# A four-layer graph network on one core: edge network on eight banks, lookups spread over three stages

**Profile.** How to read it: one execution, slowest core, us unless ns; L and a number is a source line. 1 busy time by engine, 2 the same in 40 slices (tenths; PEclk the granted TensorE clock), 3 DMA queues, 4 the chain that set the end, 5 groups by cost and what they waited for, 6 DMA issues and landing times. The chain is left out here.

```text
span 3800.3 us, 50385 instructions
## 1 busy us (share of the span) xinstructions
PE 2973.1 (78%) x13792; PEld 2097.3 (55%) x13793; DVE 2509.2 (66%) x6721; ACT 1770.8 (47%) x4660; POOL 2108.8 (55%) x1808
## 2 busy tenths in 40 slices
PE   4999999999998896884674567869878869982984
PEld 3666666666666664553453334535545549971552
DVE  5888788888888988998893345543336650028884
ACT  3666666666666660010673334432225533320885
POOL 4666666666664330000786776537767747750676
PEclk9888888888888888997887788875655556765555
DMA  2444455444457774442773223335547655531441
GB/s 89 141 142 143 142 142 143 140 143 142 142 151 226 225 210 135 129 132 73 197 205 83 73 73 108 91 90 161 161 135 202 200 145 157 163 104 41 142 150 63
DMA packets 800947, 525.92 MB, mean 138 GB/s; under 512 B 53672, under 2 KB 758673, under 8 KB 800596
## 3 DMA queue, kind: packets, MB, share of 16 engines
q1 hardware_dynamic: 742294, 460.29, 39.8%
q0 software_dynamic: 51200, 49.58, 6.8%
q10 hardware_dynamic: 7200, 13.14, 1.1%
HBM read 355.40 MB, written 210.09 MB: 149 GB/s over the span
## 5 line engine op out<-in xcount | busy, mean ns | idle before, releaser
L752 POOL TENSOR_TENSOR rows_u<-rows_x,c_b_p 125x1024 f32<-125x1024 f32 (+1 forms) x125 | 295.0, 2360 | 347.9 <-DMA rows_x<-in_x 328.3
L872 PE MATMUL rows_psO<-row_out,rows_x1T 128*125 128x130 f32 (+1 forms) x2000 | 445.9, 310 | 8.1 <-DVE rows_out L1005 7.7
L873 PE MATMUL rows_psO<-hidden_out,rows_hT 128*125 128x130 f32 (+1 forms) x2000 | 440.5, 307 | 0.0
L872 PEld LDWEIGHTS rows_psO<-row_out,rows_x1T 128*125 128x125 f32 (+1 forms) x2000 | 370.6, 224 | 91.1 <-issue 90.2
L873 PEld LDWEIGHTS rows_psO<-hidden_out,rows_hT 128*125 128x125 f32 (+1 forms) x2000 | 356.1, 221 | 0.0
L978 PE MATMUL rows_psO<-mix,rows_mixT 16*125 16x390 f32 (+1 forms) x750 | 283.1, 514 | 87.2 <-DVE rows_mixT L962 86.8
L855 PE MATMUL rows_psT<-rows_x1T,hidden_in 128*128 128x500 f32 (+1 forms) x500 | 301.5, 689 | 8.4 <-ACT rows_x1T L849 8.1
L2179 POOL DMA_INDIRECT out<-b_out,out_ix x200 | 199.5, 998 | 184.8 <-ACT b_out L2168 125.1
L978 PEld LDWEIGHTS rows_psO<-mix,rows_mixT 16*125 16x125 f32 (+1 forms) x750 | 137.4, 195 | 267.1 <-DVE rows_mixT L962 184.7
L508 POOL DMA_INDIRECT l_src<-d,found x200 | 212.2, 1061 | 125.8 <-DMA l_src<-s 68.2
L1712 PEld LDWEIGHTS conv_psA<-c_L_gnn_W,conv_agg 128*128 128x128 f32 x800 | 170.9, 315 | 184.5 <-DVE conv_agg L1767 109.3
(11 more groups left out here) (353 smaller groups left out, 7521.0 us busy)
## 6 DMA issues: line engine op xcount, KB each, us to landing
rows_x<-in_x SPq DMA_DIRECT2D x100, 500.0 KB
out<-rows_out SPq DMA_DIRECT2D x100, 500.0 KB
s<-rows_x SPq DMA_DIRECT2D x50, 512.0 KB, 4.7
b_x<-d SPq DMA_DIRECT2D x100, 256.0 KB
h_dst<-in_dst_ext ACTq DMA_DIRECT2D x50, 256.5 KB, 3.8
s<-rows_ends SPq DMA_DIRECT2D x50, 256.0 KB, 3.0
d<-rows_ends SPq DMA_DIRECT2D x50, 256.0 KB, 3.0
rows_x<-s SPq DMA_DIRECT2D x25, 512.0 KB
```

What stands on the lines that cost most here:

```text
L752: pool.tensor_tensor(self.u[0:P, b], self.x[0:P, b], self.k.c["b_p"][0:P, 0:D].unsqueeze(1).to_broadcast([P, UT, D]), ALU.add).then_inc(se ...
L872: pe.matmul(self.tile(u, t), self.x1T[:, b, h, at:at + P], self.k.row_out[:], start=(t == lo), stop=False, skip_group_check=True)
L873: last = pe.matmul(self.tile(u, t), self.hT[:, b, h, at:at + P], self.k.hidden_out[:], start=False, stop=(t == hi - 1), skip_group_check=True)
```

**Timings so far.**

| | before |
|---|---|
| median of three runs | 3809.21 us (3793.65 to 3818.19) |
| profiled execution, its own time | 3802.07 us |
| span of the profile | 3800.3 us |
| busy: TensorE (PE), VectorE, ScalarE, GpSimd | 2973.1, 2509.2, 1770.8, 2108.8 us |
| granted TensorE clock, mean of the span | 0.767 of full speed |

**Reference program.**

```python
# layer 0
scores = jnp.sum(q[dst] * k[src], axis=1) / sqrt(d)
alpha = segment_softmax(scores, dst)
agg = segment_sum(v[src] * alpha[:, None], dst)
x = layernorm(x + relu(agg @ Wp.T + bp + x))
# layer 1
m = relu(concatenate([x[src], x[dst]], axis=1) @ W_edge + b_edge)
rst = (1 + eps) * x + segment_sum(m, dst)
x = layernorm(x + (relu(rst @ W1 + b1) @ W2 + b2))
```

**Modification.** The edge network gets a pair of banks for each of its four products (`psD`, `psS`, `psM`, `psZ`), and its work on a pair is spread over one more turn: turned, mixed, deep, late. z is no longer copied out of PSUM: ScalarE squares it and VectorE scales it from the bank, one chunk at a time. The source rows get six buffers. Of the lookups 20 go into `softmax0`, 144 into `attention0_sum`, and 36 into `edge_mlp`, 2 a turn. In `attention0_sum` the bias is added by a matmul of a row of ones with the bias's row, in place of GpSimd's addition. The core of the diff, with the new turns of the edge network's engines in the order SyncE, GpSimd, TensorE, ScalarE, VectorE:

```diff
-FOUND_EARLY = 100
+FOUND_SOFT, FOUND_SUM, FOUND_TURN = 20, 144, 2
+SRC_BUFS = 6
...
@@ softmax0 @@
+        @block.gpsimd
+        def _(pool):
+            for n in range(FOUND_SOFT):
+                find_places(pool, k, n).then_inc(s["found"], 16)
+            pool.wait_ge(s["found"], 16 * FOUND_SOFT)
...
@@ attention0_sum @@
-            places = iter(range(FOUND_EARLY))
-
-            def turn(loading, gathering, front, back, older):
-                for b in (0, 1):
-                    if front:
-                        j = front.buf(b)
-                        pool.wait_ge(s["loaded_x"][j], 16 * uses(front))
-                        wait_count(pool, s["agg_ready"], front.before().at(b))
-                        pool.tensor_tensor(biased[:, j], x[:, j], c["b_p"][:].unsqueeze(1).to_broadcast([D, T, D]), ALU.add).then_inc(s["biased_ready"], 1)
-                for n in islice(places, FOUND_EARLY // pairs):
-                    find_places(pool, k, n).then_inc(s["found"], 16)
-            unrolled_turns(pairs, turn)
-            pool.wait_ge(s["found"], 16 * FOUND_EARLY)
+            for n in range(FOUND_SOFT, FOUND_SOFT + FOUND_SUM):
+                find_places(pool, k, n).then_inc(s["found"], 16)
+            pool.wait_ge(s["found"], 16 * FOUND_SUM)
...
-                        pe.wait_ge(s["biased_ready"], back.at(b))
-                        pe.matmul(psA[b][:], c["identity"][:], flat(biased, j), start=True, stop=False, skip_group_check=True)
+                        pe.wait_ge(s["loaded_x"][j], 16 * uses(back))
+                        pe.matmul(psA[b][:], c["identity"][:], flat(x, j), start=True, stop=False, skip_group_check=True)
+                        pe.matmul(psA[b][:], c["ones"][0:1, :], c["b_p"][0:1, :].unsqueeze(1).to_broadcast([1, T, D]), start=False, stop=False, skip_group_check=True)
...
+                        dve.wait_ge(s["loaded_x"][j], 16 * uses(back))
...
@@ edge_mlp @@
+        src = sb("src", [D, SRC_BUFS, T, D])
+        dst, x2 = (sb(n, [D, BUFS, T, D]) for n in ("dst", "x2"))
+        dstheld, neigh, srcT, biased = (sb(n, [D, BUFS, CH]) for n in ("dstheld", "neigh", "srcT", "biased"))
+        message, rst, hT = (sb(n, [D, 2, CH]) for n in ("message", "rst", "hT"))
+        square = sb("square", [D, 2, T, D])
...
+        psD, psS, psM, psZ = bank("psD"), bank("psS"), bank("psM"), bank("psZ")
...
+        def all_turns(turn):
+
+            def pair(t):
+                return Pair(t // 2, t % 2) if 0 <= t < pairs else None
+            for t in range(pairs + 3):
+                turn(*(pair(t + ahead) for ahead in (3, 2, 1, 0, -1, -2, -3)))
...
+            def turn(early, loading, gathering, turned, mixed, deep, late):
+                for b in (0, 1):
+                    if early:
+                        sp.wait_ge(s["srcT_ready"], turned.at(b))
+                        load_src(early, b)
                 for b in (0, 1):
                     if loading:
+                        sp.wait_ge(s["dstT_ready"], turned.at(b))
+                        load_dst(loading, b)
+                for b in (0, 1):
+                    if late:
+                        sp.wait_ge(s["x2_ready"], late.at(b))
+                        sp.dma_start(chunk(k.d[2], late.n(b)), x2[:, late.buf(b)]).then_inc(s["stored"][late.buf(b)], 16)
...
+            done = FOUND_SOFT + FOUND_SUM
+            places = iter(range(done, k.tiles))
             for b in (0, 1):
                 gather(Pair(0, 0), b)
+
+            def turn(early, loading, gathering, turned, mixed, deep, late):
+                for n in islice(places, FOUND_TURN):
+                    find_places(pool, k, n).then_inc(s["found"], 16)
+                for b in (0, 1):
+                    if gathering:
+                        wait_count(pool, s["found"], 16 * ((gathering.n(b) + 1) * T - done))
+                        gather(gathering, b)
...
+            def turn(early, loading, gathering, turned, mixed, deep, late):
+                for b in (0, 1):
+                    if turned:
+                        j = src_buf(turned, b)
+                        wait_count(pe, s["srcT_kept"], turned.n(b) - 1)
+                        pe.wait_ge(s["gathered"][j], 16 * T * src_uses(turned, b))
                         for t in range(T):
+                            last = pe.transpose(psS[b][:, t * D:(t + 1) * D], src[:, j, t], c["identity"][:])
+                        last.then_inc(s["srcT_ready"], 1)
+                for b in (0, 1):
+                    if turned:
+                        j = turned.buf(b)
+                        wait_count(pe, s["dstheld_ready"], turned.n(b) - 1)
+                        pe.wait_ge(s["loaded_d"][j], 16 * uses(turned))
+                        for t in range(T):
+                            last = pe.transpose(psD[b][:, t * D:(t + 1) * D], dst[:, j, t], c["identity"][:])
                         last.then_inc(s["dstT_ready"], 1)
                 for b in (0, 1):
+                    if mixed:
+                        pe.wait_ge(s["dstheld_ready"], mixed.at(b))
+                        wait_count(pe, s["relu_ready"], mixed.n(b) - 1)
+                        pe.matmul(psM[b][:], c["L1_Wb"][:], dstheld[:, mixed.buf(b)], start=True, stop=False)
+                        pe.wait_ge(s["srcT_kept"], mixed.at(b))
+                        pe.matmul(psM[b][:], c["L1_Wa"][:], srcT[:, mixed.buf(b)], start=False, stop=True).then_inc(s["message_ready"], 1)
+                for b in (0, 1):
+                    if deep:
+                        pe.wait_ge(s["rst_ready"], deep.at(b))
+                        wait_count(pe, s["x2_ready"], deep.n(b) - 1)
+                        pe.matmul(psZ[b][:], c["L1_gnn_W1"][:], rst[:, b], start=True, stop=True).then_inc(s["hidden_ready"], 1)
+                for b in (0, 1):
+                    if deep:
+                        pe.wait_ge(s["hT_ready"], deep.at(b))
+                        pe.wait_ge(s["biased_ready"], deep.at(b))
                         for t in range(T):
                             at = slice(t * D, (t + 1) * D)
+                            pe.matmul(psZ[b][:, at], biased[:, deep.buf(b), at], c["identity"][:], start=(t == 0), stop=False, skip_group_check=True)
+                            last = pe.matmul(psZ[b][:, at], hT[:, b, at], k.hidden_out[:, 0:D], start=False, stop=(t == T - 1), skip_group_check=True)
                         last.then_inc(s["z_ready"], 1)
+            all_turns(turn)
 
         @block.scalar
         def _(act):
+            def turn(early, loading, gathering, turned, mixed, deep, late):
+                if late:
+                    act.wait_ge(s["size_ready"], turn_of(late))
                     act.activation(sd[:], size[:], ACT.Sqrt, bias=k.eps_ln[:, 0:1], scale=1.0 / D).then_inc(s["root_ready"], 1)
+                for b in (0, 1):
+                    if turned:
+                        act.wait_ge(s["srcT_ready"], turned.at(b))
+                        wait_count(act, s["message_ready"], turned.before().at(b))
+                        act.activation(srcT[:, turned.buf(b)], psS[b][:], ACT.Copy).then_inc(s["srcT_kept"], 1)
+                for b in (0, 1):
+                    if mixed:
+                        act.wait_ge(s["dstheld_ready"], mixed.at(b))
+                        wait_count(act, s["z_ready"], mixed.before().at(b))
+                        act.activation(biased[:, mixed.buf(b)], dstheld[:, mixed.buf(b)], ACT.Identity, bias=k.second_bias[:, 0:1]).then_inc(s["biased_ready"], 1)
+                for b in (0, 1):
+                    if mixed:
+                        act.wait_ge(s["message_ready"], mixed.at(b))
+                        wait_count(act, s["sum_ready"], mixed.n(b) - 1)
+                        act.activation(message[:, b], psM[b][:], ACT.Relu, bias=c["b_edge"][:, 0:1]).then_inc(s["relu_ready"], 1)
+                for b in (0, 1):
+                    if deep:
+                        act.wait_ge(s["hidden_ready"], deep.at(b))
+                        wait_count(act, s["z_ready"], deep.n(b) - 1)
+                        act.activation(hT[:, b], psZ[b][:], ACT.Relu, bias=c["b_1"][:, 0:1]).then_inc(s["hT_ready"], 1)
+                for b in (0, 1):
+                    if deep:
+                        act.wait_ge(s["z_ready"], deep.at(b))
+                        wait_count(act, s["size_ready"], turn_of(deep) - 1)
+                        act.activation(flat(square, b), psZ[b][:], ACT.Square).then_inc(s["square_ready"], 1)
+            all_turns(turn)
             act.wait_ge(s["bounded"], 1)
             act.activation(degree_root[:], degree[:], ACT.Sqrt).then_inc(s["degree_root"], 1)
 
             def same(pair, b):
                 return k.same[:, pair.n(b) * CH:(pair.n(b) + 1) * CH]
 
+            def turn(early, loading, gathering, turned, mixed, deep, late):
+                def hold(b):
+                    j = turned.buf(b)
+                    dve.wait_ge(s["dstT_ready"], turned.at(b))
```

(178 more changed lines are left out.)

14 lines of the change are left out of this document (removed).

**After the run.** Run time went down by 3.6%.

| | before | after |
|---|---|---|
| median | 3807.07 us (4 runs) | 3671.68 us (3665.23 to 3675.34, 4 runs) |
| ratio, 95% interval | | 0.9644 [0.9609, 0.9679] |
| profiled execution, span | 3802.07, 3800.3 us | 3674.86, 3673.1 us |
| softmax (VectorE's first instruction to that of the sum) | 28.1 us | 32.3 us |
| first sum (to the edge network's first clearing) | 206.3 us | 200.4 us |

The change takes 135 us off, where 135 were forecast. In the two traces the edge network is 143.6 us shorter, and softmax and first sum together 1.7 us. The rest of the two spans, where the kernels have the same instructions, is 18 us longer in the execution after.

What follows compares the result with a forecast made beforehand. It took GpSimd's issues, then a ring through shared banks, to pace the edge network: 499 us to 351 us, some 148 us less, minus 13 us given back, 135 us less. It predicted 3674 us, between 3640 and 3715 us.

Steps and rivals of the forecast that it cites:

- GpSimd's 10 issues set 18 turns at 13.7 us: Edge network after the change: GpSimd's 10 issues a turn were expected to take 13.7 us, for 18 turns.
- The chain takes 17.4 us in each of 14 turns: Edge network before the change: once lookups end, dependencies through two shared bank pairs were taken to cost 14 x 17.4 us.
- the sum: Edge network before the change, as the prediction reckoned it: 11 x 23.2 + 14 x 17.4 = 499 us.
- The 7 last turns take 13 us, one more turn of drain another 13 us, and waits 8 us: Edge network after the change: 104 us for 7 turns and drain, plus 8 us for waits in the deeper pipeline.
- The 13 us: Edge network after the change: expected length of each of 7 turns without lookups and of one turn of drain.
- the 11 us that the prediction had as their floor: Edge network after the change: GpSimd's floor for a turn once its 18 turns of 10 issues are over, 11 us.
- 5 us given back in the softmax, nothing gained in the first sum: Softmax: 20 lookups, about 27 us, estimated to cost 5 us; first sum: GpSimd still nearly fills 212 us, no gain.
- the ring that had to go: Edge network before the change: dependency through two shared bank pairs, setting 17.4 us a turn with no engine that busy.

**Why the prediction was right, and which of its terms were off.**

The main cause of the gain is GpSimd's track in the edge network. Before, it made 300 indirect DMAs there, 100 lookups and 200 gathers, from first to last in 465.9 us, 52.7 us of them in waits for source rows. Now it makes 236 in 327.7 us and waits for nothing between the first and the last. That is 138.2 of the 143.6 us by which the stage went from 517.3 to 373.7 us in the two traces: 52.7 us are waits, 85.5 us are issuing, with 64 lookups less. The medians of the kernels differ by 135 us.

In turns: with 9 lookups and 8 gathers, 17 issues, 11 turns took 23.4 us each; with 10 issues a turn now takes 13.8 us. The other 14 turns were held by a chain through all engines, 16.5 us as a mean; now a turn without lookups takes 11.2 us, and from its third on GpSimd's 8 gathers set it.

Each part gains alone. With the lookups moved alone the kernel took 0.9802 of before, with the eight banks and the deeper order alone 0.9870, with both 0.9644. A turn lasts as long as the longer of GpSimd's issues and the chain. Moving lookups alone brought all turns to the chain's 16.4 us. The new order alone left 11 turns to GpSimd's 17 issues and cut the other 14 from 16.5 to 11.7 us, GpSimd's 8 gathers. Only the two together bring 18 turns to 13.8 us and the others to 11.2 us.

Point by point:

- *GpSimd's 10 issues set 18 turns at 13.7 us.* Right: 13.8 us. Taking all lookups out of the stage shortened it by 38 us more, which TensorE as the limit would not have allowed. The Trainium skill, page "Perfetto Trace Analysis", section "What 'DMA-bound' means", describes this kind of limit: the issuing engine's track is filled with DMA instructions, whose profiled time is the making of descriptors and not the moving of data. The trace agrees: GpSimd's issues of 1.00 us and more stood 0.30 us apart, while the DMA engines were busy for 0.44 of a window of one such turn.
- *The chain takes 17.4 us in each of 14 turns.* Wrong in size: that was one turn, at a granted clock of 0.80. The mean from 2296.21 to 2510.43 is 214.22 / 13 = 16.5 us, and two of these turns, at a clock of 1.00, took 15.0 us. GpSimd ran ahead of the chain at first, so outside its 11 turns with lookups its track took 209.0 us, where the sum has 14 x 17.4 = 243.6 us: 35 us too many before the change.
- *The 7 last turns take 13 us, one more turn of drain another 13 us, and waits 8 us.* Too much, 112 us in sum: outside its 18 turns with lookups GpSimd's track took 79.9 us, which is 32 us less. The 13 us lay between TensorE's 13.9 us at the clocks of before and 11 us at the full clock. TensorE ran at the full clock, 21.32 us busy in 21.32 us of two turns, and then waited for GpSimd, whose 8 gathers took 11.6 us, near the 11 us that the prediction had as their floor. The extra turn cost nothing where the pace is set: from GpSimd's last gather to the convolution's first it was 46.6 us before and 42.6 us after.
- *5 us given back in the softmax, nothing gained in the first sum.* Near: 4.2 us more and 5.9 us less. With the bias back on GpSimd, beside 144 lookups, the first sum took 273.7 us, so the matmul is what lets the lookups move there.

So the mechanism held for the turns with lookups and for the ring that had to go, but that the number was met is luck: two errors of 35 and 32 us, one before and one after the change, cancelled. The three stages together got 145.3 us shorter in the traces, 10 us more than the medians show; what took these 10 us back in the rest of the kernel is not known. The six source buffers carried nothing: with four the ratio was 0.9645. Which of the banks, the extra turn and the dropped copy of z shortened the chain most was not tried. Before, the program and the trace show one ring, from W1 over z, the turned sources in the same banks, the mixing product, the message and the scan back to W1; TensorE waited for the copy of z and for `l_rst` in it. A source buffer is loaded again only when TensorE has turned it, so GpSimd's waits hang on this ring too.

```profile
2383.96 1.15 PE L1502 MATMUL l_psY<-c_identity,l_src 128*128 128x128 f32 x8 [0.79 <-ACT l_z L1523]
2390.63 1.12 PE L1478 MATMUL l_psY<-l_rst,c_L_gnn_W 128*128 128x512 f32 x2 [2.10 <-DVE l_rst L1568]
2392.62 2.08 PE L1478 MATMUL l_psY<-l_rst,c_L_gnn_W 128*128 128x512 f32 x2 [0.86 <-DVE l_rst L1568]
```

**What to carry to other kernels.**

Count GpSimd's indirect DMAs by stage, not by kernel: at 1.31 us each, 64 of them moved out of a stage that GpSimd paced, most of them into a stage with room, took 79.5 us off it, and the last 36 were worth nothing to move, since the only room left was a short softmax. Follow the engine that sets the pace from its first instruction of the stage to its last: its issues and its waits, with what lies ahead and behind, add up to the stage both before and after, and show at once what is left, here 236 issues without a wait. Where turns differ in what bounds them, price each kind of turn by itself, and measure a chain over many turns: the one turn of 17.4 us read here stood for a mean of 16.5 us.

**What the runs showed of the hardware that was not expected.**

The granted clock rose where waits went away, but a wait alone did not bring it down. The same 1500 products of the edge network kept TensorE busy for 341 us at a granted clock of 0.81 and for 288 us at 0.91. Before, in the turn that begins at 2390.63 us, at a clock of 0.80, the first chunk's W1 product took 1.12 us and the second 2.08 us, near the factor of two between its levels of 2.4 and 1.2 GHz, after TensorE had stood idle for 2.10 and 0.86 us. But the turn that begins at 2327.41 us holds the same two waits at a clock of 1.00 (timeline, window):

```profile
2327.41 1.12 PE L1478 MATMUL l_psY<-l_rst,c_L_gnn_W 128*128 128x512 f32 x2 [2.10 <-DVE l_rst L1568]
2329.39 1.13 PE L1478 MATMUL l_psY<-l_rst,c_L_gnn_W 128*128 128x512 f32 x2 [0.86 <-DVE l_rst L1568]
```

```profile
2327.41:2342.43 15.02, 11.28 (x60) 7.40 (x60) 9.08 (x10) 7.16 (x12) 8.67 (x9) 1.00 0.38 108
```

After the change the stretch from 2143 to 2157 us holds a wait of 3.15 us, also at 1.00. What decides whether the clock falls is not shown here.

A small VectorE instruction was held while GpSimd worked on tiles. In the run with the bias back on GpSimd, an addition of 128x8 values, 0.17 us for its neighbours, took 3.15 us and ended with GpSimd's two additions, at 1904.3 us (timeline):

```profile
1901.10 0.17 DVE L1400 TENSOR_TENSOR b_diff<-b_stats 128x8 f32<-128x8 f32 x1
1901.18 3.15 DVE L1401 TENSOR_TENSOR b_both<-b_stats 128x8 f32<-128x8 f32 x1
1901.81 2.49 POOL L1330 TENSOR_TENSOR b_biased<-b_x,c_b_p 128x512 f32<-128x512 f32 x2
```

The 25 instructions of that line took 1.36 us as a mean there and 0.17 us without GpSimd's additions. Over the stage VectorE was busy for 219.7 us in place of 163.0 us. Scans and larger instructions kept their durations (1.28 us a scan in both).
